# Norm and routing of three expert layers in one block, logits made by expert

### What is the reference?

```python
def _moe_forward(x, w_gate, w_noise, Wd, bd, Wu, bu):
    xf = x.reshape(-1, d)
    logits = xf @ w_gate
    top_logits, top_idx = jax.lax.top_k(logits, k1)
    top_k_gates = jax.nn.softmax(top_logits[:, :TOP_K], axis=-1)
    gates = gates.at[rows, top_idx[:, :TOP_K]].set(top_k_gates)
    h = jax.nn.relu(jnp.einsum('td,edb->teb', xf, Wd) + bd[None, :, :])
    y = jnp.einsum('teb,ebd->ted', h, Wu) + bu[None, :, :]
    out = jnp.einsum('te,ted->td', gates, ADAPTER_SCALE * y)
```

### Which lines change?

The norm becomes a class whose parts run in the same block as the routing. The logits are made by expert: the router is the stationary operand and 512 tokens move, 8 matmuls, four groups side by side in the partitions of one bank, each waiting only for its group's norm. ScalarE copies the two banks, TensorE turns them (8 transposes), and VectorE takes the logits from there into the layout of before. The last VectorE operation writes the gates by expert; TensorE turns them with 2 transposes (8 experts) or 4 (16), ScalarE copies them once, and one DMA stores them to DRAM. Layer 1 also needs the plain gates for its last matmul of a group (`tail`): `feed_forward` now loads them from DRAM behind the first spread loads. `windows = ema.load()` moves from between norm and routing to behind the block that holds both.

```diff
@@ feed_forward
+        if tail is not None:
+            plain_in = st.sem(tag + "_plain_in@sp")
...
                         if tail is not None:
+                            pe.wait_ge(plain_in, count(16))
                             m = nc.tensor.matmul(k.bank(6), tail, gates.plain[:, bass.ts(g, GW)], start=False, stop=True)
...
                     if picks:
                         for i in range(RING):
                             load(0, i)
+                    if tail is not None:
+                        nc.sync.dma_start(gates.plain[:, :], gates.dram).then_inc(plain_in, 16)
@@ route becomes normed_route
     with Stage(nc) as st:
+        norm = Norm(k, st, k.x, k.h, tag + "_ln", side=side)
...
-                for t in range(NT):
-                    m = nc.tensor.matmul(lg[:, t, :], k.h[:, t * 128:t * 128 + 128], router_w)
-                m.then_inc(logits_mm, 1)
+                norm.tensor(pe)
+                for g in range(G):
+                    rows = slice(32 * (g % 4), 32 * (g % 4) + E)
+                    norm.wait(pe, g)
+                    nc.tensor.matmul(k.bank(g // 4)[rows, :], router_w, k.h[:, g * GW:g * GW + GW], tile_position=(0, rows.start))\
+                        .then_inc(logits_mm, 1)
+                for i in range(2):
+                    pe.wait_ge(logits_sb, count(i + 1))
+                    for t in range(TPG):
+                        m = nc.tensor.transpose(k.bank(i)[:, t * 128:t * 128 + 128], lgs[:, i, t * 128:t * 128 + 128], k.w("c_ident"))
+                    m.then_inc(logits_turned, 1)
...
                     pairs_of_chunks(pe, up_and_gate, down)
-                    pe.wait_ge(out_sb, count(G))
                 pe.wait_ge(ready, count(1))
-                for t in range(NT):
-                    m = nc.tensor.transpose(k.ps[0:E, t * 128:t * 128 + 128], wgt[:, t, :], k.w("c_ident"))
-                    if t % TPG == TPG - 1:
-                        m.then_inc(turned, 1)
+                for j in range(NB):
+                    m = nc.tensor.transpose(k.bank(7)[:, j * 128:j * 128 + 128],
+                                            by_expert[:, 128 // NT * j:128 // NT * (j + 1), :].rearrange("p e t -> p (e t)"),
+                                            k.w("c_ident"))
+                m.then_inc(turned, 1)
 
             @block.sync
             def _(sp):
-                half = T // 2
-                for i in range(2):
-                    sp.wait_ge(evacuated, count((i + 1) * G // 2))
-                    nc.sync.dma_start(gates.dram[:, i * half:i * half + half], gates.plain[:, i * half:i * half + half])\
-                        .then_inc(kept, 16)
-                sp.wait_ge(kept, count(32))
...
+                if side is not None:
+                    side.sync(sp)
+                sp.wait_ge(evacuated, count(1))
+                nc.sync.dma_start(gates.dram.rearrange("e (t c) -> (e t) c", c=128).rearrange("(j p) c -> p j c", p=128),
+                                  gate_rows[:, :, :]).then_inc(kept, 16)
+                sp.wait_ge(kept, count(16))
...
             def _(act):
+                norm.scalar(act)
+                for i in range(2):
+                    act.wait_ge(logits_mm, count(4 * i + 4))
+                    nc.scalar.copy(lgs[:, i], k.bank(i)).then_inc(logits_sb, 1)
...
-                for g in range(G):
-                    act.wait_ge(turned, count(g + 1))
-                    nc.scalar.copy(gates.plain[:, g * GW:g * GW + GW], k.bank(g)[0:E, :]).then_inc(evacuated, 1)
+                act.wait_ge(turned, count(1))
+                nc.scalar.copy(gate_rows.rearrange("p j c -> p (j c)"), k.bank(7, NB * 128)).then_inc(evacuated, 1)
...
             def _(dve):
+                norm.vector(dve)
...
+                def take_logits(to, i):
+                    dve.wait_ge(logits_turned, count(i + 1))
+                    return nc.vector.tensor_copy(
+                        to[:, 16 * i:16 * i + 16, :].rearrange("p (q t) e -> p q t e", q=4),
+                        k.bank(i).rearrange("p (t q x) -> p q t x", t=TPG, q=4)[:, :, :, 0:E])
...
-                nc.vector.tensor_tensor(wgt[:, :, :], wgt[:, :, :], over(rc), ALU.mult).then_inc(ready, 1)
+                nc.vector.tensor_tensor(by_expert.rearrange("p e t -> p t e"), wgt[:, :, :], over(rc), ALU.mult).then_inc(ready, 1)
@@ l1_ffn
-    layer_norm(k, k.x, k.h, "l1f_ln", side=ema)
-    windows = ema.load()
     with ExitStack() as stack:
         gates = Gates(k, "l1f", 8, stack, per=2)
-        route(k, "l1f_route", 8, 2, k.w("l1f_gate"), "logits", gates)
+        normed_route(k, "l1f", 8, 2, k.w("l1f_gate"), "logits", gates, side=ema)
+        windows = ema.load()
         feed_forward(k, "l1f", ACT.Relu, [(k.w(f"l1f_wd_{i}"), k.w(f"l1f_bd_{i}"), None, k.w(f"l1f_wu_{i}"), i)
                                           for i in range(4)], k.x, gates=gates, tail=k.w("l1f_bu"))
     windows.finish()
```

More of the change, by code:

```diff
@@ L138, in bank, with __init__ @@
         return self.ps[:, i * 512:i * 512 + n]
[L141 to L149, removed]
+class Norm:
+    def __init__(self, k, st, src, dst, tag, gain=None, bias=None, final=None, side=None):
+        self.k, self.src, self.dst, self.gain, self.bias, self.final, self.side = k, src, dst, gain, bias, final, side
+        (self.mean_ready, self.centred, self.squared, self.var_ready, self.logged, self.rstd_ready, self.scaled, self.normed) = st.sem(
+            *[f"{tag}_{n}" for n in (
+                "mean_ready@pe centred@dve squared@act var_ready@pe logged@act rstd_ready@act scaled@dve normed@dve").split()])
+        self.sq = st.sb(f"{tag}_squares", [D, T])
@@ L150, in layer_norm @@
         if side is not None:
             side.allocate(st)
-        with st.block() as block:
[L154 to L245, removed]
@@ new lines, in wait, with tensor, mean, variance @@
+    def wait(self, eng, g):
+        eng.wait_ge(self.scaled if self.gain is None else self.normed, count(g + 1))
+    def tensor(self, pe):
+        k, nc, mean_w = self.k, self.k.nc, self.k.w("c_mean")
+        def mean(g):
+            c = bass.ds(g * GW, GW)
+            nc.tensor.matmul(k.ps[:, c], mean_w, self.src[:, c]).then_inc(self.mean_ready, 1)
+        def variance(g):
+            c = bass.ds(g * GW, GW)
+            pe.wait_ge(self.squared, count(g + 1))
+            nc.tensor.matmul(k.ps[:, c], mean_w, self.sq[:, c]).then_inc(self.var_ready, 1)
+        mean(0)
+        mean(1)
+        mean(2)
+        with pe.Fori(0, G - 3) as g:
+            variance(g)
+            mean(g + 3)
+        for g in range(G - 3, G):
+            variance(g)
@@ new lines, in scalar, with square, rstd @@
+    def scalar(self, act):
+        k, nc, eps, side = self.k, self.k.nc, self.k.w("c_eps"), self.side
+        nc.scalar.preload_act_table_set("natural_log_exp_and_others")
+        def square(g):
+            act.wait_ge(self.centred, count(g + 1))
+            act.wait_ge(self.mean_ready, count(1))
+            nc.scalar.activation(self.sq[:, bass.ds(g * GW, GW)], self.dst[:, bass.ds(g * GW, GW)], ACT.Square)\
+                .then_inc(self.squared, 1)
+        def rstd(g):
+            v = k.ps[:, bass.ts(g, GW)]
+            act.wait_ge(self.var_ready, count(g + 1))
+            act.wait_ge(self.mean_ready, count(1))
+            nc.scalar.activation(v, v, ACT.Ln, bias=eps).then_inc(self.logged, 1)
+            act.wait_ge(self.mean_ready, count(1))
+            act.wait_ge(self.logged, count(g + 1))
+            nc.scalar.activation(v, v, ACT.Exp, scale=-0.5).then_inc(self.rstd_ready, 1)
+        if side is not None:
+            side.act_sigmoids(act)
+        square(0)
+        square(1)
+        if side is not None:
+            side.act_log(act)
+        rstd(0)
+        square(2)
+        if side is not None:
+            side.act_powers(act)
+        with act.Fori(1, G - 2) as g:
+            rstd(g)
+            square(g + 2)
+        rstd(G - 2)
+        rstd(G - 1)
@@ new lines, in vector, with centre, scale @@
+    def vector(self, dve):
+        k, nc, src, dst = self.k, self.k.nc, self.src, self.dst
+        def centre(g):
+            c = bass.ds(g * GW, GW)
+            dve.wait_ge(self.mean_ready, count(g + 1))
+            nc.vector.tensor_tensor(dst[:, c], src[:, c], k.ps[:, c], ALU.subtract).then_inc(self.centred, 1)
+        def scale(g):
+            c = bass.ts(g, GW)
+            dve.wait_ge(self.rstd_ready, count(g + 1))
+            if self.final is not None:
+                by_row = lambda a: a[:, c].rearrange("p (l s) -> p l s", s=S)
+                nc.vector.tensor_tensor(self.final(g), by_row(dst), by_row(k.ps), ALU.mult).then_inc(self.scaled, 1)
+            elif self.gain is None:
+                nc.vector.tensor_tensor(dst[:, c], dst[:, c], k.ps[:, c], ALU.mult).then_inc(self.scaled, 1)
+            else:
+                nc.vector.scalar_tensor_tensor(dst[:, c], dst[:, c], self.gain, k.ps[:, c],
```

(147 more changed lines are left out.)

### What does the profiler show before the change?

One profiled execution on the slowest core, in us unless ns is written; L12 is line 12 of the kernel. 1 busy time (PEld: TensorE's weight loads), 2 busy tenths in 40 slices (PEclk: granted clock), 3 DMA queues, 4 the chain that ended last, 5 costly groups with the idle time before them and its releaser, 6 DMA issues. The chain is left out here.

```text
span 2587.3 us, 45247 instructions
## 1 busy us (share of the span) xinstructions
PE 2201.0 (85%) x16226; PEld 1228.9 (47%) x16226; DVE 1542.3 (60%) x2066; ACT 1109.1 (43%) x1823; POOL 370.7 (14%) x336
## 2 busy tenths in 40 slices
PE   6998888896877988767888799999898768899999
PEld 3664335533664346435666444444363365344443
DVE  3986247765873353649999445555553485655555
ACT  4664455413763354446677322222554413322222
POOL 1440012010101001004555000000001201400000
PEclk7999899897997978878999799999998967999999
DMA  4000000055427300000000021111100000133333
GB/s 192 2 2 5 0 0 2 1 182 163 116 79 104 93 1 1 0 1 2 3 3 2 1 59 50 51 49 49 59 1 0 0 1 0 43 104 108 104 108 89
DMA packets 66383, 118.32 MB, mean 46 GB/s; under 512 B 23184, under 2 KB 23184, under 8 KB 65552
## 3 DMA queue, kind: packets, MB, share of 16 engines
q1 hardware_dynamic: 66256, 116.50, 15.5%
HBM read 97.01 MB, written 19.46 MB: 45 GB/s over the span
## 5 line engine op out<-in xcount | busy, mean ns | idle before, releaser
L930 PE MATMUL banks<-h_normed,weights_experts 128*128 (+1 forms) x512 | 264.2, 598 | 8.6 <-PEq L1087 8.6
L933 PE MATMUL banks<-h_normed,weights_experts 128*128 (+1 forms) x512 | 263.2, 596 | 0.0
L966 ACT ACTIVATE l3f_activated<-banks 128x512 f32<-128x512 f32 x128 | 76.5, 597 | 259.7 <-PE banks L930 259.7
L966 ACT ACTIVATE l2f_activated<-banks 128x512 f32<-128x512 f32 x128 | 76.4, 597 | 258.8 <-PE banks L930 258.8
L1010 DVE TENSOR_TENSOR l2f_multiplied<-l2f_activated,banks 128x512 f32<-128x512 f32 x128 | 87.8, 686 | 147.1 <-PE banks L933 147.1
L1010 DVE TENSOR_TENSOR l3f_multiplied<-l3f_activated,banks 128x512 f32<-128x512 f32 x128 | 87.9, 687 | 146.2 <-PE banks L933 146.2
L930 PEld LDWEIGHTS banks<-h_normed,weights_experts 128*128 128x128 f32 x512 | 97.9, 192 | 131.7 <-issue 131.7
L933 PEld LDWEIGHTS banks<-h_normed,weights_experts 128*128 128x128 f32 x512 | 98.0, 191 | 124.0 <-issue 124.0
L158 PE MATMUL banks<-x_residual,weights_first 128*128 128x512 f32 (+1 forms) x192 | 114.3, 706 | 37.8 <-DMA weights_first<-packed_first 11.5
L369 POOL TENSOR_TENSOR l2x_probs<-l2x_probs,l2x_small 128x1024 f32<-128x1024 f32 x64 | 121.7, 1903 | 138.8 <-DVE l2x_small L668 138.8
L939 PE MATMUL banks<-l2f_hidden,weights_experts 128*128 128x512 f32 x256 | 131.5, 595 | 5.4 <-DVE l2f_hidden L1017 5.4
(11 more groups left out here) (484 smaller groups left out, 4596.9 us busy)
## 6 DMA issues: line engine op xcount, KB each, us to landing
l3f_gates_spread<-l3f_gate_rows SPq DMA_DIRECT2D x128, 256.0 KB, 3.5
relative_scores<-l1r_rows SPq DMA_DIRECT2D x64, 256.0 KB, 3.9
l1x_rel<-relative_scores SPq DMA_DIRECT2D x64, 256.0 KB, 3.9
l2f_gates_spread<-l2f_gate_rows SPq DMA_DIRECT2D x64, 256.0 KB, 3.4
l1f_gates_spread<-l1f_gate_rows SPq DMA_DIRECT2D x64, 128.0 KB, 3.0
weights_shared<-packed_shared SPq DMA_DIRECT2D x1, 4255.0 KB, 23.6
l2k_toeplitz<-l2k_rows SPq DMA_DIRECT2D x2, 2048.0 KB, 23.2
weights_experts<-packed_l3f SPq DMA_DIRECT2D x1, 3472.0 KB, 10.9
```

The lines of the kernel that those rows point to most:

```text
L930: m = nc.tensor.matmul(k.bank(i % 2), w1, hg)
L933: nc.tensor.matmul(k.bank(2 + i % 2), w3, hg).then_inc(rest_mm, 1)
L966: ins = nc.scalar.activation(a[:, i % 2], k.bank(i % 2), func)
```

### How fast was the old version?

| | |
|---|---|
| time, median of 3 | 2582.14 us (2580.97 to 2588.17) |
| profiled execution | 2589.13 us, span 2587.3 us |
| TensorE matmul busy | 2201.0 us (85%) |
| VectorE busy | 1542.3 us (60%) |
| ScalarE busy | 1109.1 us (43%) |
| GpSimd busy | 370.7 us (14%) |
| granted TensorE clock, mean | 0.913 of full speed |

### Did it help?

Run time went down by 0.68%.

| | before | changed |
|---|---|---|
| time, median of 6 | 2583.11 us (2580.94 to 2590.18) | 2567.55 us (2559.37 to 2571.73) |
| ratio | | 0.9932, 95% interval 0.9912 to 0.9952 |
| profiled span | 2587.3 us | 2560.8 us |

The changed kernel is 15.6 us faster; the interval allows 12 to 23 us. The two profiled executions lie 26.5 us apart. They exaggerate: the norm ahead of layer 1's experts starts 3.6 us earlier (its first squares at 771.1 us instead of 774.7) after stages that the change doesn't touch. So the stages are compared one by one, each from the start of its last norm operation.

The account below looks back on a forecast made before the run. The prediction held that nothing overlaps between norm and experts, so the routing's serial chain of engines moves the end directly. Layer 2 -14.5, layer 3 -13.4 and layer 1 +13 make -15 us: 2567 us, range 2555 to 2578.

Parts of the forecast that it names:

- all three terms: Norm to experts: layer 2 saves 14.5 us, layer 3 saves 13.4 us, layer 1 gets 13 us slower.
- Logits, forecast 10 us a layer: Between norm and routing chain: layer 2's 14.11 us VectorE wait becomes about 4, 10 saved; layer 3's 14.06 shrinks by 10.
- Turns and store, forecast 4.5 us in layer 2 and 3.4 in layer 3: Gates before experts: layer 2's 32 turns (5.33 us) become two under 1; layer 3's eight copies (3.92) become one, about 0.6.
- Layer 3, forecast 13.4 us: Norm to experts: wait shrinks by 10 us, shared expert starts that much earlier, gate copies save 3.4 us.
- Layer 1, forecast 13 us slower: Layer 1's experts: spread loads queue behind the window loads, first gated product at 841 us instead of 828.28.
- What lies ahead of the windows: Layer 1's blocks before the experts: end some 14.5 us earlier, first spread loads otherwise issued at 810 us, not 824.70.
- The sum: Whole kernel: -14.5 - 13.4 + 13 = -15 us, so 2567 us.

### Why was the prediction right, with one term too small?

The forecast was 2567 us, by two layers that gain and one that loses; measured were 2567.55 us, 15.6 us less than before (interval of the ratio 0.9912 to 0.9952). The signs of all three terms held, and the causes named for them; one term was too small for a reason that was not in it.

**The main cause of the gain** is that the serial stretch between norm and experts got shorter in layers 2 and 3. From the last norm operation to the first gated product layer 2 takes 23.28 us instead of 38.58, and layer 3 61.59 instead of 81.02. Layer 1 gives 12.9 us back: 10.4 to the first product, 2.5 in its experts.

**Logits, forecast 10 us a layer.** In layer 2 the chain of VectorE begins 3.46 us behind the last norm operation instead of 14.80: 11.3 saved. In layer 3 the shared expert begins 2.94 us behind it instead of 14.55: 11.6 saved. With the logits of before put back into the merged block the kernel took 2583.62 us (1.0002 of before). So the rest of the change, windows' cost included, only breaks even, and the logits by expert are worth 16 us over three layers by the medians, 18 by the ratios. The merge brought 6.2 us of layer 2's 11.3 by itself: no block boundary, a start ahead of the last norm operation, and 64 matmuls that took 9.65 us instead of 13.39, the first 4 us of them at a granted clock of 1.00 where nearly all had run at about 0.5 (1.0 is the 2.4 GHz level, 0.5 the 1.2 GHz level).

**Turns and store, forecast 4.5 us in layer 2 and 3.4 in layer 3.** From the last gate operation's end to the experts' first matmul layer 2 went from 9.82 to 4.75 us: 5.1 saved. The experts give 0.9 us of it back: from their first matmul to their first gated product it is 4.69 us instead of 3.76, at a granted clock of 0.50 instead of 0.65. In layer 3 the stretch from the last down projection to that matmul went from 9.97 to 5.57 us: 4.4 saved. These are read from the two traces; no run had this part alone.

**Layer 3, forecast 13.4 us, measured 19.4.** This is the mis-sized term. Beside the 1.6 and 1.0 us by which the two savings above exceed their forecasts, the sum took the shared expert as a block of fixed length that only starts earlier. It became 3.0 us shorter, from first up projection to last down projection 48.8 instead of 51.8 us. Its first 9 us, before and then changed (columns: start and end, length, busy time of TensorE, of its weight loads, of VectorE, ScalarE and GpSimd, granted clock, DMA share, GB/s):

```profile
2181.90:2190.90 9.00, 8.86 (x15) 3.49 (x14) 8.02 (x11) 4.28 (x6) 3.21 (x2) 0.71 0.00 0
```

```profile
2163.40:2172.40 9.00, 7.42 (x19) 3.19 (x18) 7.92 (x11) 5.15 (x8) 2.49 (x2) 1.00 0.00 0
```

Before, the 64 short logits matmuls left TensorE at a clock of 0.54, and the shared expert began at 0.71; changed, it begins at 1.00, with 19 matmuls in 9 us instead of 15. Two other runs had the logits of before; the shared expert's first 9 us, with the logits of before in the merged block and with the kernel before and only the window loads moved:

```profile
2181.20:2190.20 9.00, 9.00 (x16) 3.70 (x15) 7.91 (x11) 4.28 (x6) 2.89 (x2) 0.68 0.00 0
```

```profile
2207.60:2216.60 9.00, 9.00 (x16) 3.93 (x17) 8.01 (x10) 4.63 (x7) 2.67 (x2) 0.70 0.00 0
```

Both begin slowly. In the first the shared expert took 51.8 us again, but in the second 49.7, while the four traces with the logits by expert all show 48.8. So the slow start goes with the logits of before, but it can cost as little as 0.9 us. The other 2.1 us go with GpSimd's products of the shared expert: their median is 1.71 us in the two traces of 51.8 us, and 1.36 and 1.31 where the block took 49.7 and 48.8. What slows them stays open.

**Layer 1, forecast 13 us slower, measured 12.9.** The reason given was that the window loads, 4 MB, would stand in SyncE's queue ahead of the gate loads. Four runs show it.

- With the windows issued after the experts the kernel took 2538.68 us, 28.9 less than the changed one, and the first gated product came 20.4 us after the last norm operation instead of 46.4.
- With the kernel before and only the line that issues the window loads moved behind the routing it took 2610.03 us against 2585.04.
- With the windows on ScalarE's queue the gate loads were issued in 6.18 us instead of 17.50 and landed in at most 8.2 us, although the same DMA engines carried the windows. The product then waited for ScalarE, held 18.08 us by issuing: 2560.29 us.
- With the windows issued inside the merged block it took 2549.23 us; there the store of the gates was held behind them, with 7.67 us to issue it instead of 0.40.

Within the term two errors cancel, so its size came out partly by luck. What lies ahead of the windows became 16.4 us shorter, not 14.5 (from the last norm operation to the first load of the experts' block: 32.4 before, 16.0 changed). And 2.5 us of slower experts were not in the sum. The 8 us from their first gated product on, in the kernel before and with the windows issued inside the merged block (columns as above):

```profile
828.28:836.28 8.00, 7.17 (x16) 2.70 (x16) 2.77 (x4) 2.75 (x4) 0.00 (x0) 0.97 0.65 192
```

```profile
820.79:828.79 8.00, 7.17 (x11) 3.14 (x12) 2.39 (x4) 2.04 (x3) 0.00 (x0) 0.64 0.95 169
```

In the changed kernel TensorE had stood still for 26.94 us, and its next matmuls ran at the 1.2 GHz level. The Trainium skill ("TensorE: Matmul & The Clock Gate", section "HAM oscillation — how this bites in real kernels") says that a long wait for a DMA puts TensorE back to the lower clock, so that the work behind it starts slowly. The trace agrees that it starts slowly, with a granted clock of 0.50 over the 26 us of waiting and 0.67 over the 8 us behind it; but the clock was at 0.50 already in the 5 us ahead of the wait. And the wait isn't needed for the loss: with the windows issued inside the merged block TensorE waited 0.89 us for the first gated product, and the experts took the same 70.3 us (67.8 before); with the windows issued after the experts they took 69.5. What these have in common with the changed kernel is that two transposes, not 32, stand ahead of the experts, which begin at the lower level. No run changed that alone.

**The sum** lands closer to the median than its terms do. The terms as traced make -21.8 us, the medians -15.6. Both lie in the interval, and the 6 us between them can't be placed: stages that the change doesn't touch vary by a few us from one execution to the next.

### What carries over to other kernels?

Moving a large load is a change to every small transfer behind it in the same queue: look for the first small load or store that is issued after it and for who waits for that. Put the large load where the queue is idle for its whole landing time (here 29 us), not where its data happen to be ready. Try a narrow operand on the stationary side: here 8 matmul calls with 512 tokens moving replace 32 with 8 columns moving (16 instructions instead of 64), and what follows directly on TensorE, the shared expert, began at a granted clock of 1.00 instead of 0.71. Where VectorE worked alone for 10 us behind them, as in layer 2, the experts still began at 0.50.

### What did the runs show of the hardware that was not expected?

- The first seven logits matmuls do not run one behind another. They are 14 records of 592 ns and keep TensorE busy for only 1.91 us in layer 2 (the row below), where the eighth, which comes alone (two records), keeps it busy for 1.02. Four lie side by side in column groups of the array. The Trainium skill ("TensorE: Matmul & The Clock Gate", section "Part 3: Packing small matmuls — row/col tiling") says that such tiles run at the same time; the trace agrees.

```profile
1462.83 1.91 PE L1105 MATMUL banks<-h_normed,weights_experts 128*8 128x512 f32 x14
```

- The clock fell while TensorE was busy without a gap. With the logits of before in the merged block, the first 4.00 us of the short matmuls (38 records) ran at a granted clock of 1.00, and the next 5.65 us (29 records) at 0.53; in both stretches the profile has TensorE busy all the time.
- Issuing large loads isn't cheap. Two window loads held SyncE for 11.73 to 13.34 us and ScalarE for 18.08 us, and a single store behind them for 7.67 us instead of 0.40. On ScalarE the engine's own work behind the issue started that much later.
- Two queues shared the DMA engines: the second window load landed 39.8 us after its issue, instead of 28.6, when the gate loads ran beside it on another queue.
